# Softmax maxima issued 24 steps ahead instead of 26, one unit behind every half product, and two later turns in a fused attention and expert kernel

## The diff under test

LEAD goes from 26 to 24. Ahead of the steps, each half of a projection product (two matmuls or one) is followed by one unit, where whole products were followed by two; seven units with small filler matmuls become two. The turn of a group's maxima moves from its eighth to its tenth step (s == 7 to s == 9). The load for group 4 (batch 1's first) moves from step 28 to step 17. In the last batch's period some routing operations come one or two steps later, and VectorE takes one unit ahead of a cut.

```diff
-LEAD = 26
+LEAD = 24
...
-    if behind and s == (12 if g % G == 1 else 1) and g + 3 < NGROUP:
+    if behind and s == (12 if g in (G + 1, 2 * G + 1) else 1) and g + 3 < NGROUP:
         yield "load", g + 3
...
-    if s == 7 and g + 1 < NGROUP:
+    if s == 9 and g + 1 < NGROUP:
         yield "turn_max", g + 1
     table = {B: LAST_ROUTE_AT, B - 1: LATE_ROUTE_AT}.get(c // PERIOD, ROUTE_AT)
...
-LATE_ROUTE_AT = {9: ["attn_t0"], 10: ["attn_t1"], 11: ["proj0"], 13: ["proj1"], 38: ["stats0", "stats1"],
-                 39: ["variance", "norm"], 44: ["x1_t0"], 46: ["x1_t1"], 47: ["router"], 49: ["router_t"],
+LATE_ROUTE_AT = {9: ["attn_t0"], 10: ["attn_t1"], 11: ["proj0"], 13: ["proj1"], 40: ["stats0", "stats1"],
+                 41: ["variance", "norm"], 46: ["x1_t0"], 47: ["x1_t1"], 48: ["router"], 49: ["router_t"],
...
             row_max(0)
             cut_first(1, 4, 3)
             row_max(1)
+            row_max(2)
             cut_first(3, 5, 4)
-            for u in range(2, LEAD):
+            for u in range(3, LEAD):
                 row_max(u)
...
+            def qk_and_units(m, out):
+
+                for k in range(2):
+                    mm = pe.matmul(out, w_qkv[:, k, m * P:(m + 1) * P], xnT[:, k, :], start=(k == 0), stop=(k == 1))
+                    if k == 1:
+                        mm.then_inc(qkv_ready, 1)
+                    units(1)
+
+            def v_and_units(j, out):
+
+                for t in range(2):
+                    for k in range(2):
+                        mm = pe.matmul(out[:, t * C:(t + 1) * C], xnT[:, k, (2 * j + t) * P:(2 * j + t + 1) * P],
+                                       w_qkv[:, k, 2 * C:3 * C], start=(k == 0), stop=(k == 1))
+                    if t == 1:
+                        mm.then_inc(qkv_ready, 1)
+                    units(1)
...
             units(2)
-            product_qk(3, bank(5)).then_inc(qkv_ready, 1)
-            units(2)
-            for j in range(2):
-                product_v(j, bank(6 + j)).then_inc(qkv_ready, 1)
-                units(2)
+            qk_and_units(3, bank(5))
+            v_and_units(0, bank(6))
+            v_and_units(1, bank(7))
             pe.wait_ge(xn_done, 2)
-            pe.wait_ge(v_out, 2)
             for k in range(2):
+                pe.wait_ge(v_out, k + 1)
                 turn_x(k, bank(6 + k)).then_inc(xnT_ready, 1)
-            units(2)
+                units(1)
             pe.wait_ge(xnT_done, 4)
             for half in range(2):
                 pe.wait_ge(lo_done[half], 2)
-            for m in range(3):
-                if m == 2:
-                    pe.wait_ge(hi_done, 4 + 1)
-                product_qk(m, bank(4 + m % 2)).then_inc(qkv_ready, 1)
-                units(2)
-            units(1)
+            qk_and_units(0, bank(4))
+            qk_and_units(1, bank(5))
+            pe.wait_ge(hi_done, 4 + 1)
+            qk_and_units(2, bank(4))
             pe.wait_ge(hi_done, 4 + 2)
-            product_qk(3, bank(5)).then_inc(qkv_ready, 1)
-            units(2)
+            qk_and_units(3, bank(5))
             turn_max(0)
-            product_v(0, bank(6)).then_inc(qkv_ready, 1)
-            units(1)
+            v_and_units(0, bank(6))
+            pe.wait_ge(misc_free, 1)
+            v_and_units(1, bank(7))
             pe.wait_ge(hi_done, 4 + 3)
-            for _ in range(2):
-                keep_busy(2, bank(4))
-                units(1)
-            pe.wait_ge(misc_free, 1)
-            product_v(1, bank(7)).then_inc(qkv_ready, 1)
             for _ in range(LEAD - unit.n):
                 keep_busy(2, bank(4))
                 units(1)
```

## The program it belongs to

```python
def attention(x, context):                 # x is the layer norm of the input
    qkv = (x @ w_qkv.T).reshape(B, N, 3, H, D).transpose(2, 0, 3, 1, 4)
    q, k, v = qkv[0], qkv[1], qkv[2]
    k = concatenate([context_k, k], axis=2)          # 512 + 512 keys
    v = concatenate([context_v, v], axis=2)
    attn = softmax(einsum('bhnd,bhmd->bhnm', q * D ** -0.5, k))
    out = einsum('bhnm,bhmd->bhnd', attn, v)
    return out @ w_proj.T + b_proj
x = x + tanh(g_xattn) * attention(layernorm(x), ctx)
# top 2 of 8 experts per token, each expert takes at most 256 tokens per choice
x = x + tanh(g_ffn) * experts(layernorm(x), softmax(layernorm(x) @ router_w))
```

## Baseline

| | |
|---|---|
| time, median of 3 | 684.89 us (678.75 to 684.95) |
| the profiled execution | 681.63 us, span 679.9 us |
| PE busy | 648.7 us, 95% |
| DVE busy | 475.2 us, 70% |
| ACT busy | 441.7 us, 65% |
| POOL busy | 271.9 us, 40% |
| mean granted TensorE clock | 0.984 of full speed |

### Its profile

One profiled execution on the slowest core, in us unless ns is written; L12 is line 12 of the kernel. 1 busy time (PEld: TensorE's weight loads), 2 busy tenths in 40 slices (PEclk: granted clock), 3 DMA queues, 4 the chain that ended last, 5 costly groups with the idle time before them and its releaser, 6 DMA issues.

```text
span 679.9 us, 13044 instructions
## 1 busy us (share of the span) xinstructions
PE 648.7 (95%) x4976; PEld 379.8 (56%) x4976; DVE 475.2 (70%) x719; ACT 441.7 (65%) x789; POOL 271.9 (40%) x347
## 2 busy tenths in 40 slices
PE   8989997999999999999999999997999999999993
PEld 6536333343434334435333433436799899889983
DVE  7878997889568998667999699216656544644550
ACT  2413886788677888667888788764546644754550
POOL 6063344110254470245360220065765366447533
PEclk9989998899999999999999999999999999999997
DMA  7699629654107854005985000024175545535012
GB/s 253 217 182 189 207 80 196 136 106 71 32 1 191 145 127 70 3 1 166 146 242 72 2 2 2 1 93 155 43 245 155 143 95 140 170 95 143 9 18 31
DMA packets 49280, 74.42 MB, mean 109 GB/s; under 512 B 6796, under 2 KB 32501, under 8 KB 49224
## 3 DMA queue, kind: packets, MB, share of 16 engines
q1 hardware_dynamic: 42504, 64.05, 38.9%
q0 software_dynamic: 6720, 9.61, 7.1%
HBM read 46.86 MB, written 27.36 MB: 109 GB/s over the span
## 4 chain that ended last, share of the span: by engine, by line
PE 83%; DVE 7%; ACT 3%; issue 2%; DMA 2%; POOL 1%; SPq 1%; POOLq 0%; DVEq 0%
PE ps L1478 21%; PE ps L1498 19%; PE ps L1659 13%; PE ps L1671 12%; PE ps L1386 3%; PE ps L1337 2%; PE ps L1392 2%; DVE mx L1069 2%; PE ps L1541 2%; ACT pexp L903 2%; PE ps L1508 1%; ACT o_t L909 1%; PE ps L1532 1%; DVE stats L1008 1%; POOL out L787 1%
## 5 line engine op out<-in xcount | busy, mean ns | idle before, releaser
L1069 DVE TENSOR_REDUCE mx<-ps 128x1 f32<-128x1024 f32 x256 | 311.8, 1224 | 61.1 <-PE ps L1337 59.7
L903 ACT ACTIVATE pexp<-ps 128x512 f32<-128x512 f32 x512 | 277.9, 598 | 54.5 <-PE ps L1478 46.6
L1337 PE MATMUL ps<-k,q 48*128 48x512 f32 x512 | 187.0, 449 | 6.7 <-DMA k<-k_parts 3.4
L1478 PE MATMUL ps<-q,k 50*128 50x512 f32 x512 | 190.1, 449 | 0.5 <-DVE o_natT L1179 0.4
L1498 PE MATMUL ps<-pexp,v_ones 128*32 128x256 f32 x2048 | 165.1, 395 | 4.6 <-ACT o_t L909 4.1
L1478 PEld LDWEIGHTS ps<-q,k 50*128 50x128 f32 x512 | 78.1, 186 | 96.3 <-ACT pexp L903 54.6
L1498 PEld LDWEIGHTS ps<-pexp,v_ones 128*32 128x32 f32 x2048 | 41.0, 108 | 96.7 <-issue 72.6
L1337 PEld LDWEIGHTS ps<-k,q 48*128 48x128 f32 x512 | 77.0, 186 | 16.5 <-DVE mx L1069 7.1
L969 ACT ACTIVATE hid<-ps 128x512 f32<-128x512 f32 x64 | 38.4, 600 | 66.7 <-PE ps L1659 60.2
L552 POOL TENSOR_TENSOR neg_parts<-neg_m,held_p 16x128 fp32r<-16x128 f32 x16 | 6.2, 389 | 176.2 <-ACT neg_m L817 176.2
L1671 PE MATMUL ps<-w_hi,hid_hi 128*128 128x256 f32 x256 | 72.7, 284 | 0.0
(11 more groups left out here) (172 smaller groups left out, 823.0 us busy)
## 6 DMA issues: line engine op xcount, KB each, us to landing
w_raw<-w SPq DMA_DIRECT2D x16, 1024.0 KB, 7.4
k<-k_parts SPq DMA_DIRECT2D x90, 128.0 KB, 4.9
q<-q_parts SPq DMA_DIRECT2D x90, 64.0 KB, 4.6
xe<-slot_rows SPq DMA_DIRECT2D x9, 518.0 KB, 4.5
slot_rows<-empty SPq DMA_DIRECT2D x16, 259.0 KB, 4.3
ctxk<-ctx_kT SPq DMA_DIRECT2D x4, 512.0 KB, 6.8
v_stash<-ctx_v SPq DMA_DIRECT2D x4, 512.0 KB, 7.7
k_parts<-ctx_hi SPq DMA_DIRECT2D x4, 512.0 KB, 3.5
```

Source lines behind the costliest of these rows:

```text
L903: act.activation(buf[:, 2 * pair + j, :], scores_bank(st.n), ACT.Exp).then_inc(exp_done, 1)
L1069: dve.reduce_max(mx[:, u // SLOTS_PER_GROUP % 2, at:at + 1], bank(2 * (u % 2), 2).rearrange("p a t -> p (a t)"), AX_X).then_inc(max_done, 1)
L1337: mm = pe.matmul(bank(2 * (u % 2) + at), q6[rows, col, qt * P:(qt + 1) * P], k6[rows, col, at * 512:(at + 1) * 512], start=True, stop=True)
L1478: pe.matmul(scores_bank(st.n), k6[rows, col, kt * P:(kt + 1) * P], q6[rows, col, :], start=True, stop=True).then_inc(st_ready, 1)
```

## A guess before measuring

TensorE was taken to bound the attention; 11 us removed (7.3 at group 4's load, about 4 at the start) against some 13 to 15 us added by the order on GpSimd gave 687 us, range 676 to 697.

## On the chip

The edit cost 3.2% of the run time.

| | before | after |
|---|---|---|
| time, median | 684.92 us (678.75 to 688.08) | 712.18 us (701.24 to 729.26) |
| ratio | | 1.0319, 95% interval 1.025 to 1.0387 |
| profiled execution, span | 679.9 us | 706.3 us |
| mean granted TensorE clock | 0.984 | 0.954 |

The change made the kernel slower by 3.2%.

A forecast was written before the change was run, and what follows sets the result against it.

The forecast's parts named there:

- what is removed: Ahead of the steps and at group 4: waits and slow stretches of TensorE vanish, 11 us removed in all.
- the reordered start: Ahead of the steps: 1.41 us wait and half-speed product go, two units with fillers move into steps; about 4 us gained.
- the sooner load of group 4: Batch 1's first group: load 11 steps sooner removes the 3.40 us k wait and some 3.9 us behind it, 7.3 us.
- which order turns round: GpSimd's list: context cuts and scatter now run ahead of the maxima, so shift rows land late; some 13 to 15 us added.
- Wrong step 1: Context cuts ahead of maxima: group 1 loses up to 1 us, group 2 waits near 5 us plus a slow spell near 4.
- The two waits of the forecast: Shift rows late behind the context cuts: up to 1 us at group 1, near 5 us at group 2.
- Wrong step 2: Scatter of batches 0 and 1 ahead of maxima: twice 2 us of wait and perhaps part of a slow spell, 5 us.
- Wrong step 3: Last period's late routing and the copy of o_natT: the prediction has no term for a wait there.

## Looking back

### Why the prediction was wrong

The prediction was 687 us, range 676 to 697. The time was 712.18 us, 3.2% slower (ratio 1.0319, 1.025 to 1.0387).

Some words used below: the shift rows are the two extra rows of q that carry a group's negated maxima, and the group's score steps wait for them. A spell is a stretch at half the granted TensorE clock. Losses are counted by the starts of the same transposes in two profiled executions.

**The main cause.** The later turn of the maxima put 4.3 us of context cut and 10.2 us of scatter issues ahead of the maxima in GpSimd's in-order list. TensorE then waited 4.07, 3.82 and 2.8 us for the shift rows at groups 1, 7 and 11, and each wait was followed by a spell; with both, the three places cost 10.6, 7.0 and 9.5 us. With the turn one step sooner, which puts the maxima first again, the waits are gone: the median fell from 712.18 to 687.27 us, two runs took 677 us (ratio 0.9899, 0.9825 to 0.9972) and two 697 and 698 us. With the turn left at the tenth step but cut and scatter put two steps later, 10.7 us of waits became 0.5 and the ratio 0.9995.

The later turn alone, in the kernel before, took it to 724.29 us, but mostly by another way: 9.2 us of waits for k and 3.0 us of waits for the shift rows, with a spell behind three of the five. The k rows are loaded behind stores that stand behind the shift rows in SyncE's queue, which may be why; that was not tried by itself. So a later turn is dear in either kernel, and the waits for the shift rows are what it costs in the changed one.

**Right: what is removed.** The prediction put 4 us on the reordered start and 7.3 us on the sooner load of group 4. Step 0 starts 4.0 us sooner, and between steps 37 and 53 another 7.7 us are gained. The 4.0 is partly luck. The terms named for it (a 1.41 us wait, 1.67 us of half-speed product, two units with fillers at 1.3 us) add up to 5.7 and not to 4. And the half-speed product was not there in every execution: with the later turn alone, whose start is that of the kernel before with the same 1.41 us wait, the product took 1.98 us and step 0 came at 61.1 us instead of 62.9. (Ahead of the steps the kernel before has six units with fillers, not seven.)

**Right: which order turns round.** It said that context cuts and scatter would run ahead of the maxima and that the shift rows would come late. For the scatter it had them land at 239 us against 237.2 wanted. The parts were done at 234.3, as forecast, and TensorE was ready at 237.7, but the rows let it go on only at 241.5. Their four DMAs had been issued by 237.0, so the landing took 4.5 us where 2 were estimated, with the DMA engines busy (share 0.97 from 237 to 241.5 us). At group 1, with the DMA engines idle before (share 0.01 from 79 to 82 us), it took 1.2 us.

**Wrong step 1: which group pays for the cuts.** It gave group 1 at most 1 us, and group 2 about 5 us and a spell of 4 us. Group 1 waited 4.07 us: the context landed 10.5 us after the start of its DMA at 63.5 us (8.4 in the kernel before), so the cut began only at 74.1 us and ended at 78.5, and TensorE stood ready at 79.2. After that wait and its spell TensorE was 6.6 us late and group 2 found its rows in time. When small filler matmuls ran during the waits of groups 1, 7 and 11 and kept the clock up, group 2 did wait, 1.64 us. The two waits of the forecast exclude each other in part, since the first delays the consumer of the second. That the 10.6 us at group 1 came near the 9 to 10 us forecast for the two groups is luck.

**Wrong step 2, the largest: the price of the scatter, and in it that of a spell.** It put both waits at the scatter at 5 us together, twice 2 us and "perhaps part of a slow spell". They cost 16.5 us: 6.6 of waits and 9.9 of spells. It had priced a spell at 4 us elsewhere, from the 3.9 us lost behind group 4's wait in the kernel before, but put hardly any on these two; each of them set one off. With fillers in the three waits the granted clock stayed at 1.00, and by the transposes the three spells had cost 16 us, more than the 10.7 us of waits themselves. A spell does not end with the work that comes back: at group 1 the windows show 14.27 of 15 us busy at 0.50. In the section "Part 1: The HAM clock gate" of TensorE: Matmul & The Clock Gate the Trainium skill says that "the default state is throttled, and activity releases the throttle". The fall at each of these waits and the full clock with fillers agree; the 7 to 15 us of nearly full work at half clock show that the release can be long in coming.

**Wrong step 3: a wait never looked for.** The late routing moved by two steps, to steps 40 and 41 of the last period. VectorE's list has variance, three Newton steps and normalisation ahead of the copy of o_natT at step 41. In the kernel before they came two steps ahead of it and the wait was 0.44 us; now they come at the same step, and TensorE waited 2.40 us, with 6.2 us lost between the transposes of steps 229 and 245. The diff showed this move, and the prediction priced none of it. With the turn one step sooner and this copy ahead of the routing, the kernel took 671.16 us, in four runs within 1.5 us of each other.

**The sum.** Removed 11.7 us; added 10.6 at group 1, 7.0 and 9.5 at the scatter and 6.2 at the copy, which is 33.3, with some 5 us of small waits and late half clock: 26.4 us more in the profiled executions. The forecast had 11 removed and 13 to 15 added.

**Open.** How long a spell lasts: the same 2.4 us wait for o_natT was followed by about 10 us of half clock in one kernel's profile and by some 55 us in another's. The last 2.3 us of the change's loss go with half clock in the last batch's routing (between 495 and 502 us there). All four profiled kernels with the 2.4 us wait for o_natT show it, and none of the three without; why is not shown.

### What to carry to other kernels

Where engines walk one list, moving an operation by two steps is a change of order on every engine: go down each in-order engine and each DMA queue and ask what now stands ahead, and what is the slack of the one that waits. Price a wait of TensorE of 2.4 us or more with the spell behind it, which here cost about as much again or more, and let fillers stand where a wait can't be avoided. A gain at the start of a kernel also takes slack from whatever does not come sooner with it: at group 1 TensorE was 4 us early, and the context was not.

### What the runs showed of the hardware

The spell behind a wait was far from constant: after 2.4 us of idle TensorE the clock was at half for about 10 us or for 55 us, with TensorE 100% busy. In the profile with the turn at the ninth step every window of 5 us from 420 to 470 us is like these two in busy time and clock:

```profile
440.00:445.00 5.00, 5.00 (x22) 0.50 0.00 0
465.00:470.00 5.00, 5.00 (x32) 0.50 0.39 118
```

Whether a spell comes at all goes with the length of the wait, in the seven profiled executions between 15 and 480 us. All ten waits of 2.4 to 4.6 us had one. Of the six waits of 1.4 to 1.7 us two had one and four had none, and the same 1.41 us wait of the same code ahead of the steps had one in one execution and none in another.

The spread of a kernel's times goes with the waits too: the kernels with a wait for o_natT of 2.4 us spread over 20 us and more, as did the one with only the later turn, which waited 4.56 and 3.20 us for k. The kernel before, with one wait of 3.40 us, spread over 8 to 16 us, and the one without any wait of a microsecond and a half over 1.5 us, in four runs.
